# Splitting relu's result from PSUM, one-hot comparisons with an f32 row, and both layers of a graph network restaged

**Profile.** How to read it: one execution, slowest core, us unless ns; L and a number is a source line. 1 busy time by engine, 2 the same in 40 slices (tenths; PEclk the granted TensorE clock), 3 DMA queues, 4 the chain that set the end, 5 groups by cost and what they waited for, 6 DMA issues and landing times. The chain is left out here.

```text
span 3622.0 us, 80596 instructions
## 1 busy us (share of the span) xinstructions
PE 2361.1 (65%) x28686; PEld 1969.6 (54%) x28686; DVE 2691.1 (74%) x7882; ACT 818.5 (23%) x2133; POOL 2326.7 (64%) x2318
## 2 busy tenths in 40 slices
PE   4246665555556666555566666568888888888885
PEld 3134444434344444434444545368878887888884
DVE  5347776666667777666777774788988988889996
ACT  1001111101011111110111111234444444444442
POOL 1777777777777777777777750046656665666664
PEclk9867666666667676666666775589999999999998
DMA  3356555555556555555655550034434444444432
GB/s 71 91 142 153 131 129 128 129 128 129 129 136 151 137 129 129 129 128 128 154 141 129 131 133 1 0 116 142 141 130 143 141 142 131 141 141 143 142 135 86
DMA packets 174896, 451.90 MB, mean 125 GB/s; under 512 B 78204, under 2 KB 86172, under 8 KB 156460
## 3 DMA queue, kind: packets, MB, share of 16 engines
q1 hardware_dynamic: 116552, 393.72, 37.5%
q0 software_dynamic: 51712, 53.25, 7.4%
q10 hardware_dynamic: 6372, 1.41, 0.2%
HBM read 383.50 MB, written 64.73 MB: 124 GB/s over the span
## 5 line engine op out<-in xcount | busy, mean ns | idle before, releaser
L406 POOL DMA_INDIRECT gathered<-a_table,block_ids x1612 | 1586.0, 984 | 560.0 <-issue 491.3
L1064 POOL TENSOR_TENSOR messages<-messages 128x476 f32<-128x476 f32 x343 | 336.7, 982 | 564.8 <-DVE messages L1109 564.8
L597 DVE TENSOR_TENSOR messages<-messages 128x256 f32<-128x256 f32 (+1 forms) x441 | 184.3, 418 | 499.6 <-ACT messages L446 487.1
L445 ACT ACTIVATE messages<-before_relu 128x256 f32<-128x256 f32 (+1 forms) x441 | 167.6, 380 | 1529.0 <-PE before_relu L505 1526.9
L505 PE MATMUL before_relu<-rows_of_a,identity_f 128*128 128x256 f32 (+1 forms) x882 | 322.9, 454 | 258.8 <-DMA rows_of_a<-a_rows_by_edge 258.8
L988 PE MATMUL kv_up<-qkv_parts,gathers 128*128 128x128 bf16 x7203 | 461.5, 220 | 0.0
L1067 POOL TENSOR_TENSOR messages<-messages 128x476 f32<-128x476 f32 x343 | 398.9, 1163 | 62.1 <-POOL messages L1064 62.1
L988 PEld LDWEIGHTS kv_up<-qkv_parts,gathers 128*128 128x128 bf16 x7203 | 410.7, 98 | 0.0
L1025 ACT COPY scatter<-scatter_turned 128x896 bf16<-128x896 bf16 x343 | 310.9, 907 | 365.0 <-PE scatter_turned L975 365.0
L1084 DVE TENSOR_SCALAR gathers<-id_rows_spread,iota_part_from 128x1792 bf16<-128x1792 bf16 x343 | 384.8, 1122 | 4.6 <-DMA id_rows_spread<-id_rows 4.6
L997 PE MATMUL sums<-messages,scatter 128*128 128x204 bf16 x2401 | 278.1, 254 | 166.3 <-POOL messages L1067 166.3
(11 more groups left out here) (176 smaller groups left out, 3610.2 us busy)
## 6 DMA issues: line engine op xcount, KB each, us to landing
id_rows_spread<-id_rows SPq DMA_DIRECT2D x343, 448.0 KB, 3.6
edges_turned<-edge SPq DMA_DIRECT2D x196, 560.0 KB
rows_of_a<-a_rows_by_edge SPq DMA_DIRECT2D x49, 1120.0 KB
a_rows_by_edge<-gathered SPq DMA_DIRECT2D x44, 1120.0 KB, 4.3
gathered<-a_table,block_ids POOLq DMA_INDIRECT x1612
qkv_table<-qkv_parts SPq DMA_DIRECT2D x50, 144.0 KB, 3.5
a_rows_by_edge<-gathered SPq DMA_DIRECT2D x4, 576.0 KB, 2.8
a_table<-a_rows SPq DMA_DIRECT2D x13, 128.0 KB, 2.0
```

The lines of the kernel that those rows point to most:

```text
L406: pool.indirect_dma_start(GB[s][:, k * F:k * F + F], None, atable, bass.IndirectOffsetOnAxis(block_ids[s][:, k:k + 1], 0)).then_inc(s_gb[s ...
L1064: pool.tensor_tensor(m[:, :, 1, :], m[:, :, 0, :], top[:, :, 0, :], ALU.subtract).then_inc(s_r1, 1)
```

**Timings so far.**

| | before |
|---|---|
| median of 3 runs | 3619.58 us |
| profiled execution, its own time | 3623.79 us |
| its span | 3622.0 us |
| busy: VectorE (DVE) | 2691.1 us, 74% |
| busy: TensorE (PE) | 2361.1 us, 65% |
| busy: GpSimd (POOL) | 2326.7 us, 64% |
| busy: ScalarE (ACT) | 818.5 us, 23% |

**Task.**

```python
h = maximum(layernorm(x), 0)
z = concatenate([h[src], edge_attr], -1)
m = relu(z @ W1 + b1) @ W2 + b2
msum = segment_sum(m, dst);  deg = segment_sum(ones, dst)
x = x + gamma * normalized(msum / maximum(deg, 1) + h) + beta

h = maximum(layernorm(x), 0)
q, k, v = h[src] @ qTrans, h[dst] @ kTrans, h[dst] @ vTrans      # by heads
e = exp(clip(sum(q * k), -10, 10))
out = x + segment_sum(e / (segment_sum(e, src)[src] + 1e-8) * v, src)
```

**Patch.** Everything is computed as before; buffers, order, operands and loops differ. In layer 0 the one-hots of bins and ranks have two buffers, the place matmuls of a window run in the next window between its second and third rank chunk, the first rest reads the sum before relu from PSUM and applies the maximum with zero itself, the two sets of 35 comparisons read the row of numbers in f32 and still write bf16, and the loops over windows are written out. `prepare`, `nodes` and `finish` work in four parts of 12, 12, 12 and 13 tiles; in `nodes` the f32 copy of q, k and v goes from VectorE to ScalarE. The first two blocks of ids are loaded in `prepare`. In `layer1` the loops are written out.

```diff
+PARTS = [(0, 12), (12, 24), (24, 36), (36, NT)]
...
 # prepare
+            for c, (a, e) in enumerate(PARTS):
+                whole = min(e, NT - 1)
+                sp.dma_start(t["x"][:, a:whole, :], x[a * P:whole * P, :].rearrange("(t p) f -> p t f", p=P)).then_inc(s_x[c], 16)
...
+            for m in range(2):
+                sp.dma_start(t["block_ids"][m][:, :], src[P * WT * m:P * WT * (m + 1)].rearrange("(p k) -> p k", k=WT)).then_inc(t["ids_in"][m], 16)
...
-            v.wait_ge(s_x, 32)
-            layer_norm(v, link, t["x"], t["h"], sq, st, s_h, s_sqrt, 1)
-            v.tensor_scalar(t["h"][:, 0:NT, :], t["h"][:, 0:NT, :], 0.0, None, ALU.max).then_inc(s_h, 1)
...
+            for c, (a, e) in enumerate(PARTS):
+                v.wait_ge(s_x[c], 32 if e == NT else 16)
+                layer_norm(v, link, t["x"], t["h"], sq, st, s_h, s_sqrt, c + 1, a, e)
+                v.tensor_scalar(t["h"][:, a:e, :], t["h"][:, a:e, :], 0.0, None, ALU.max).then_inc(s_h, 1)
...
 # layer0, TensorE
                 for c in range(NC):
                     a, m = at_chunk[c], RC[c]
+                    if c == 2 and not first:
+                        placing(n - 1, 1 - s)
...
-                    pe.wait_ge(s_rl, n * NGR + (g - 1))
+                    pe.wait_ge(s_r1, n * NGR + (g - 1))
...
                 for g in range(NGR):
                     sums(n, s, half, g)
                     if g:
-                        placing(n, g - 1)
                         add(n, g - 1)
-                placing(n, NGR - 1)
                 add(n, NGR - 1)
...
-            for n in range(3):
+            for n in range(NT):
                 window(n, n % 2, n // 2)
-            with pe.Fori(0, (NT - 3) // 2) as o:
-                window(o * 2 + 3, 1, o + 1)
-                window(o * 2 + 4, 0, o + 2)
...
 # layer0, VectorE
-                        last = v.tensor_scalar(S[:, k, :], t["rowb"][:, :], dl[:, k:k + 1], None, ALU.is_equal)
+                        last = v.tensor_scalar(S[:, k, :], t["row"][:, :], dl[:, k:k + 1], None, ALU.is_equal)
...
-                    last = v.tensor_scalar(RK[:, k, :], t["rowb"][:, :], rank[:, k:k + 1], None, ALU.is_equal)
+                    last = v.tensor_scalar(RK[s][:, k, :], t["row"][:, :], rank[:, k:k + 1], None, ALU.is_equal)
...
-                v.tensor_tensor(to[:, 0:m, 1, 0:F], to[:, 0:m, 0, 0:F], top[:, 0:m, 0, 0:F], ALU.subtract).then_inc(s_r1, 1)
+                v.scalar_tensor_tensor(to[:, 0:m, 1, 0:F], pre[(s + g) % 2][:, 0:m * F].rearrange("p (t f) -> p t f", f=F), 0.0, top[:, 0:m, 0, 0:F],
+                                       ALU.max, ALU.subtract).then_inc(s_r1, 1)
...
 # nodes, VectorE
+            average(0)
+            norms(0, lambda k: None)
+            for c in range(1, len(PARTS)):
+                first = pairs[c - 1][0]
+
+                def pair_before(k):
+                    rest_of(first + k)
+                    if k:
+                        low_of(first + k - 1)
+
+                average(c)
+                norms(c, pair_before)
+                low_of(first + 5)
...
 # nodes, ScalarE
-                    act.copy(t["qkv"][:, 2 * q:2 * q + n, 0, :], pq[q % 2][:, 0:n * 3 * F].rearrange("p (t f) -> p t f", t=n)).then_inc(s_hi, 1)
...
+                    act.copy(t["qkv"][:, 2 * q:2 * q + n, 0, :], up)
+                    act.copy(qkvf[:, 2 * q:2 * q + n, :], up).then_inc(s_hi, 1)
...
 # layer1, each engine
-            with v.Fori(0, TURNS) as o:
+            for o in range(TURNS):
...
 # finish
+            for c, (a, e) in enumerate(PARTS):
+                whole = min(e, NT - 1)
+                sp.wait_ge(s_done, c + 1)
+                sp.dma_start(out[a * P:whole * P, :].rearrange("(t p) f -> p t f", p=P), t["x"][:, a:whole, :]).then_inc(s_o, 16)
```

More of the change, by code:

```diff
@@ L41 @@
 MW = F + 2
-assert sum(RC) == WT and NT % 2 == 1 and sum(BLOCKS) == ET
+assert sum(RC) == WT and NT % 2 == 1 and [e for a, e in PARTS[:-1]] == [3 * QT, 6 * QT, 9 * QT] and BLOCKS[1] == WT and sum(BLOCKS) == ET
 def last_block(n):
@@ L65 @@
 assert PER * UB == NT
-PAIR = 12 * PER
+PAIR = 2 * PER
 TURNS = (UNITS - PER) // PAIR - 1
@@ L117, in gnn @@
         t["sum"] = t["out"][:, :, 0:MW]
-        prepare(nc, t, x, sampled, w1, b1, w2, b2, gamma, beta, wq, wk, wv, atable)
+        t["block_ids"] = [sb(f"block_ids{n}", [P, WT], I32) for n in range(2)]
+        t["ids_in"] = [keep.enter_context(nc.semaphore(f"block_ids_in{n}")) for n in range(2)]
+        prepare(nc, t, x, src, sampled, w1, b1, w2, b2, gamma, beta, wq, wk, wv, atable)
         layer0(nc, t, src, dst, edge, atable, a_rows, id_rows)
@@ L255, in _ @@
             pe.wait_ge(s_c, 1)
-            pe.wait_ge(s_h, 5)
+            pe.wait_ge(s_b, 1)
+            pe.matmul(pc[:, :], t["ones"][:, 0:1], below[:, :], start=True, stop=True).then_inc(s_pc, 1)
             pe.wait_ge(s_w, 16 * 13)
             for g in range(NA + 1):
+                if g in (0, 3, 6, 9):
+                    pe.wait_ge(s_h, 5 * (g // 3 + 1))
                 if g < NA:
@@ L272, in _, with layer_norm @@
                     last.then_inc(s_pa, 1)
[L273 to L285, removed]
+def layer_norm(v, link, x, y, sq, st, s_h, s_sqrt, roots, a=0, e=NT):
+    full = [P, e - a, F]
+    b = lambda c: c.rearrange("p (t a) -> p t a", a=1).to_broadcast(full)
+    link(v.tensor_reduce(st[:, 0, a:e], x[:, a:e, :], AX.X, ALU.add))
+    link(v.tensor_scalar(st[:, 0, a:e], st[:, 0, a:e], 1.0 / F, None, ALU.mult))
+    link(v.tensor_tensor(y[:, a:e, :], x[:, a:e, :], b(st[:, 0, a:e]), ALU.subtract))
+    link(v.tensor_tensor(sq[:, a:e, :], y[:, a:e, :], y[:, a:e, :], ALU.mult))
+    v.tensor_reduce(st[:, 1, a:e], sq[:, a:e, :], AX.X, ALU.add).then_inc(s_h, 4)
     v.wait_ge(s_sqrt, roots)
-    link(v.reciprocal(st[:, 0, :], st[:, 2, :]))
-    link(v.tensor_tensor(y[:, 0:NT, :], y[:, 0:NT, :], b(st[:, 0, :]), ALU.mult))
+    link(v.reciprocal(st[:, 0, a:e], st[:, 2, a:e]))
+    link(v.tensor_tensor(y[:, a:e, :], y[:, a:e, :], b(st[:, 0, a:e]), ALU.mult))
 def tiles(g):
@@ L302, in layer0 @@
         eT = [sb(f"edges_turned{n}", [P, WIN]) for n in range(2)]
-        block_ids = [sb(f"block_ids{n}", [P, WT], I32) for n in range(2)]
+        block_ids, s_bi = t["block_ids"], t["ids_in"]
         GB = [sb(f"gathered{n}", [P, WT * F]) for n in range(2)]
@@ L314, in layer0 @@
         bins = sb("bin_of", [P, WT], BF16)
-        OH = sb("bin_onehots", [P, WT, NT], BF16)
-        OHv = sb("bin_places", [P, WT, 2, NT], BF16)
+        OH = [sb(f"bin_onehots{n}", [P, WT, NT], BF16) for n in range(2)]
+        OHv = [sb(f"bin_places{n}", [P, WT, 2, NT], BF16) for n in range(2)]
         low = sb("lowest", [P, WT])
@@ L320, in layer0 @@
         rank = sb("rank", [P, WT])
-        RK = sb("rank_onehots", [P, WT, P], BF16)
+        RK = [sb(f"rank_onehots{n}", [P, WT, P], BF16) for n in range(2)]
         cnt = sb("earlier_tiles", [WT, NT], BF16)
@@ L449, in window @@
                 counts(n)
+                if not (isinstance(n, int) and n == 0):
+                    placed(n - 1)
+                if isinstance(n, int) and n == NT - 1:
+                    placed(n)
                 for g in range(NGR):
                     relu(n, s, g)
-                placed(n)
-            for n in range(3):
+            for n in range(NT):
                 window(n, n % 2)
-            with act.Fori(0, (NT - 3) // 2) as o:
-                window(o * 2 + 3, 1)
-                window(o * 2 + 4, 0)
             act.wait_ge(s_pl_out, 32 * NT)
@@ L468, in bring @@
                 for k in range(WT):
-                    last = pe.matmul(pcnt[:, :], later[:, WT - 1 - k:2 * WT - 1 - k], OH[:, k, :], start=(k == 0), stop=(k == WT - 1))
+                    last = pe.matmul(pcnt[:, :], later[:, WT - 1 - k:2 * WT - 1 - k], OH[s][:, k, :], start=(k == 0), stop=(k == WT - 1))
                 last.then_inc(s_cnt, 1)
@@ L482, in bring, with placing @@
                     last.then_inc(s_rk, 1)
[L484 to L493, removed]
+            def placing(n, s):
+                pe.wait_ge(s_rdy, n + 1)
+                if not (isinstance(n, int) and n == 0):
+                    pe.wait_ge(s_row, n)
+                for k in range(WT):
+                    last = pe.matmul(ppl[:, :], OHv[s][:, k, :, :].rearrange("p c n -> p (c n)"), RK[s][:, k, :], start=(k == 0), stop=(k == WT - 1))
+                last.then_inc(s_pl, 1)
             def sums(n, s, half, g):
@@ L520, in window @@
                 bring(n, s)
+                if isinstance(n, int) and n == NT - 1:
+                    placing(n, s)
                 for g in range(NGR):
@@ L559, in decode, with onehots @@
                 linked(v.tensor_tensor(bins[:, :], hi[:, 0, :], out_of[:, :], ALU.add), n, 2)
-            def onehots(n):
-                if not (isinstance(n, int) and n == 0):
-                    v.wait_ge(s_pl, n)
+            def onehots(n, s):
+                if not (isinstance(n, int) and n < 2):
```

(210 more changed lines are left out.)

154 lines of the change are left out of this document (48 added, 106 removed).

**After the run.** The kernel now needs 0.5% less time.

| | before | after |
|---|---|---|
| median | 3619.35 us (4 runs) | 3600.64 us (4 runs, 3600.09 to 3602.72) |
| ratio after / before | | 0.995, 95% interval 0.9932 to 0.9967 |
| profiled execution, its own time | 3623.79 us | 3602.72 us |
| its span | 3622.0 us | 3600.9 us |
| busy: VectorE | 2691.1 us | 2812.6 us |

What follows compares the result with a forecast made beforehand. Layer 0 was taken as paced by GpSimd's gathers and, in its second half, VectorE. Savings of 46 us there (18 from the start), 30 between the layers and 5 at the output summed to 81, giving 3,537 us, range 3,480 to 3,585.

Steps and rivals of the forecast that it cites:

- The step that failed: Layer 0 windows: 2.5 us less chain against at most 2.4 us more comparisons, leaving 40.5 us against 41.5 while gathers run.
- The bound of 0.035 us for a comparison: Layer 0, VectorE: each of 70 comparisons with an f32 row costs 0 to 0.035 us more, at most 2.4 a window.
- The shorter group loop: Layer 0: 35 place matmuls leave the group loop while TensorE waits for VectorE, 2.5 us less on a window's chain.
- the gathers: Layer 0, GpSimd: 1.29 us each; with fewer collisions they could approach 1.25 us, but little of that was counted.
- Start: Before layer 0's gathers: pipelined normalization, turning and first product let the gathers start some 18 us earlier.
- Nodes: Between the layers: VectorE's serial chain, in four parts overlapped with TensorE and ScalarE, loses about 30 us.
- Output: End of the kernel: the output written in parts gives some 5 us.
- Layer 1: Layer 1: the unrolled loops are worth about nothing.
- The rival: Layer 0: f32 row adds 0.1 us a comparison, 7 a window; VectorE paces every window, some 3,700 us; slower: chance 0.05.

**Why the prediction was wrong.**

**The main cause.** The f32 row of numbers cost about 42 us, and it took back most of what the rest of the change won: with only the two rows put back to bf16, the changed kernel took 3558.46 us in place of 3600.64, and with only the rows in f32, the kernel before took 3663.42 us in place of 3621.9. The measured 18.7 us are what is left of some 60 us of gains. Layer 0, where this happened, took 30.2 us more from its first gather to its end, where 28 less were forecast.

**The step that failed** was "Both together leave the window near 40.5 us, against some 41.5 while gathers run". It set 2.5 us less for the matmuls that left the group loop against up to 2.4 us more for 70 comparisons, and kept 1 us of gain in each window. The bound of 0.035 us for a comparison was right: 35 of them in a row take 6.94 us in f32 and 5.77 in bf16, 0.033 us each, 2.3 us for the 70 of a window. But this is the top of the bound, and to keep a gain of 1 us the sum could take only some 1.5 us of it. Two other numbers in the step did not hold:

- The 41.5 us are those of neither kind of window. The windows shorter than 43 us, in most of which TensorE waits for no rows, took 40.2 us before and 41.15 after; the others 45.2 in both. In the first kind there was no microsecond to win in the step, but one to lose, and in the second a shorter chain on VectorE wins nothing, since TensorE waits for rows.
- The shorter group loop was to give 2.5 us and gave about 1: the part of a short window from its first group to the next window took 15.5 us before and 14.4 after. With the rows in bf16 and all else changed, the short windows took 38.83 us, 1.3 less than before. Once, in the last window, the delayed places even cost time: there is no next window to hide them in, and VectorE waits 5.88 us while TensorE makes them ahead of the first group.

In the ten windows from window 38 on, of which none is a long one, and in the last one this made 11.2 and 6.3 us more; the other 12.6 us of the 30.2 lie before them, where the gathers set the time.

**A term that was missing: the gathers.** The prediction left their pace alone, or hoped that they would get faster. With f32 rows a gather takes 994 ns, with bf16 rows 977 in the same kernel, and the last one ends 28 us later (2147.0 and 2119.0 us). This is not only beside the chain: the start of window 38, the one behind the last window that waits long for rows, came 23.3 us later with f32 rows (1762.20 and 1738.93 us), and that is over half of the 43.4 us that the f32 row cost in layer 0 of the changed kernel. The timeline of GpSimd and VectorE of the changed kernel shows such a gather among the comparisons for the scatter matrix:

```profile
264.33 0.94 POOL L420 DMA_INDIRECT gathered<-a_table,block_ids  x1 [0.30 <-issue]
264.51 0.50 DVE L588 TENSOR_TENSOR bin_places<-bin_onehots,dst_from 128x343 bf16<-128x343 bf16 x1
264.94 0.86 DVE L581 TENSOR_SCALAR scatter<-iota_row,place_of_dst 128x128 bf16<-128x128 f32 x4
265.58 1.46 POOL L420 DMA_INDIRECT gathered<-a_table,block_ids  x1 [0.30 <-issue]
265.72 0.51 DVE L588 TENSOR_TENSOR bin_places<-bin_onehots,src_from 128x343 bf16<-128x343 bf16 x1
266.15 0.67 DVE L581 TENSOR_SCALAR scatter<-iota_row,place_of_dst 128x128 bf16<-128x128 f32 x3
```

The gather of 1.46 us starts while four f32 comparisons run and lasts until three more are done; the one before it takes 0.94. In the timelines 105 of the 1,612 gathers of the changed kernel take 1.25 us or more, 87 of them with a comparison beside them; with the rows in bf16 it is 14, and 1. Gathers that run for more than half of their time beside comparisons take 1029 ns in the mean with f32 rows and 993 with bf16 rows; those during which VectorE is idle take 944 in both kernels. That f32 comparisons make the gathers longer is also shown by the mean of all of them in both pairs of kernels (977 to 994 ns in the changed kernel, 984 to 993 in the kernel before); what it is that they share, no row names.

The Trainium skill, "VectorE: DVE Perf Modes", section "The perf-mode tier table", lets this kind of operation run at four elements a cycle in bf16 and at two in f32; at the clock of 0.96 GHz that the same page of the Trainium skill gives for VectorE, 128 elements then differ by an estimated 0.033 us. The measured 0.033 agrees, if a comparison that reads f32 and writes bf16 counts as one in f32. The Trainium skill, "SBUF — State Buffer", section "Who interferes with whom", says that such an operation, in a mode with both ports, holds the ports that it shares with GpSimd for its whole length and that GpSimd, if it comes second, is blocked until then, while two SBUF inputs alone disturb only a GpSimd instruction that reads SBUF. The longer gathers beside the comparisons agree with the first. On the second, with nothing changed but the first rest (what the first bf16 part leaves of a sum) read from SBUF again, the gathers beside the subtractions took 987 ns in place of 952, so that two SBUF inputs did go with longer gathers; the mean of all gathers stayed at 993 ns, against 994, and the time at 3602.1 us, against 3600.6. Which port was shared, no run shows.

**The other terms.**

- Start: 18 us were forecast, 17.2 came (first gather at 53.72 instead of 70.95 us).
- Nodes: 30 us were forecast, 13.7 came. The mechanism was right, the size not: in four parts an operation of 12 tiles takes 0.96 us where the one of 49 tiles took 3.42, so four of them are longer than the one; VectorE's busy time between the layers fell only from 113.0 to 110.3 us; and in two of the parts VectorE now stands for 5.8 us until ScalarE has copied the first q, k and v (5.83 us before 2271.58 us), which the overlap was to avoid.
- Output: 5 us were forecast, 2.4 came.
- Layer 1: the term was put at nothing without a reason, and 18 us came. The trace of before shows four long units at the two returns of its loop, 9.89, 5.08, 10.01 and 4.66 us where the median is 3.43: 15.9 us more than four median units, and with the loops put back in the changed kernel layer 1 took 1199.3 us instead of 1180.9. The busy shares and the costliest groups, on which the prediction relied, do not show this.

**The rival.** The slower outcome in the prediction had the f32 row at 0.1 us for each comparison, and 3,700 us. It named the operand that did the harm, but at three times its size: the measured 0.033 us was inside the forecast's own bounds, and the kernel did not become slower.

What stays open: why the group loop became 1 us shorter. That the first rest is read from PSUM is not the reason: with it read from SBUF again and nothing else changed, the loop took 14.2 us, against 14.4. That the places left the loop is the likelier reason, but it wasn't tried by itself, nor was the wait of TensorE for the first rest before it writes into a PSUM buffer again. It wasn't tried either how the f32 cost divides between the two sets of 35.

**What to carry to other kernels.**

When two engines pace a stage in turn, sort the steps into those that wait and those that don't before taking a mean: here they took 45.2 and 40.2 us, and a mean near 41.5 was true of neither. Then find the last long wait: before it the pace of the other engine counts, behind it the step of this one, and here the f32 row cost 23 us in the first stretch and 20 in the second. Price an operand's type twice, once on its own engine (0.033 us for each of 3,430 comparisons) and once on the engine beside it (17 ns for each of 1,612 gathers): the second was not in the sum. A stage cut into parts gains only what was idle; count what each part pays anew, and look for long steps at the returns of a loop, which no share shows.

**What the runs showed that was not expected.**

- A tensor_scalar of 128 x 128 elements to bf16 takes 0.033 us longer with an f32 source than with a bf16 one, and the indirect DMAs of GpSimd were 9 to 17 ns longer in the mean of all 1,612. Those that ran mostly beside these operations took 1029 ns in place of 993.
- Reading one of a subtraction's two inputs from PSUM instead of SBUF took the gathers beside the subtractions from 987 to 952 ns, while neither the mean of all gathers nor the kernel's time moved. The other kernels here fall the same way: 1003 and 1005 ns with SBUF, 955 and 959 with PSUM.
- A return of a loop of 84 units cost layer 1 about 8 us, with gaps such as 3.09 us on VectorE and 2.70 us on TensorE in the first instructions of the next turn. The Trainium skill, "Runtime: NRT & Kernel Launch", section "Instruction fetch mechanics", says that a jump to a target outside the instructions at hand must fetch them first; gaps that wait for nothing but "issue" agree with that, though no row here names the fetch.
